# First attention, ScalarE's order: turned probability tiles rounded before the next head's first exponents, keys rounded after the normalising

**Profile.** One profiled execution on the slowest core, in us unless ns is written; L12 is line 12 of the kernel. 1 busy time (PEld: TensorE's weight loads), 2 busy tenths in 40 slices (PEclk: granted clock), 3 DMA queues, 4 the chain that ended last, 5 costly groups with the idle time before them and its releaser, 6 DMA issues. The chain is left out here.

```text
span 1643.3 us, 25443 instructions
## 1 busy us (share of the span) xinstructions
PE 1484.9 (90%) x7696; PEld 1220.5 (74%) x7696; DVE 1016.4 (62%) x2543; ACT 851.9 (52%) x2181; POOL 534.4 (33%) x465
## 2 busy tenths in 40 slices
PE   5899999999999999999967999997679899986798
PEld 3778878888788888888855888875557777764587
DVE  5666666666666666666635333344568888887543
ACT  1665555555565555555532333301578888894210
POOL 3563464534645345463220000003241313110500
PEclk9999999999999999999988999997889999997899
DMA  4010010100101001000002111002433434331000
GB/s 144 20 39 20 27 33 19 32 19 26 32 25 33 13 26 38 19 13 7 5 16 84 58 57 57 19 0 77 102 57 74 93 76 97 71 65 66 41 27 26
DMA packets 37470, 71.98 MB, mean 44 GB/s; under 512 B 4977, under 2 KB 5361, under 8 KB 36849
## 3 DMA queue, kind: packets, MB, share of 16 engines
q1 hardware_dynamic: 29664, 55.35, 11.0%
q0 software_dynamic: 7728, 15.73, 5.4%
HBM read 60.58 MB, written 10.49 MB: 43 GB/s over the span
## 5 line engine op out<-in xcount | busy, mean ns | idle before, releaser
L724 ACT ACTIVATE a_probs<-a_probs,a_least 128x128 f32<-128x128 f32 (+3 forms) x256 | 143.1, 560 | 261.8 <-DVE a_least L626 257.3
L634 DVE TENSOR_TENSOR a_probsT_lo<-a_ps_turn,a_probsT_hi 128x512 fp32r<-128x512 f32 (+3 forms) x256 | 119.2, 486 | 166.8 <-ACT a_probsT_hi L732 165.2
L377 POOL TENSOR_TENSOR a_rotated<-a_by_cos,a_by_sin 128x512 f32<-128x512 f32 x80 | 103.0, 1288 | 230.2 <-DVE a_by_sin L649 228.4
L1528 ACT ACTIVATE a_probs<-a_probs,a_least 128x128 f32<-128x128 f32 (+3 forms) x256 | 142.2, 560 | 12.3 <-DVE a_least L1431 10.0
L1431 DVE CUSTOM_DVE_ANT_0 a_probs<-a_ps_score,a_causal 128x128 f32<-128x128 f32 (+3 forms) x256 | 117.1, 486 | 41.3 <-PE a_ps_score L1319 31.9
L387 POOL TENSOR_TENSOR a_query_lo<-a_rotated,a_query_hi 128x512 fp32r<-128x512 f32 x64 | 82.9, 1295 | 167.5 <-ACT a_query_hi L744 167.5
L524 PE MATMUL a_ps_turn<-ident,a_probs 128*128 128x128 f32 x640 | 107.6, 285 | 26.5 <-ACT a_probs L780 26.5
L732 ACT CAST a_probsT_hi<-a_ps_turn 128x512 fp32r<-128x512 f32 (+3 forms) x256 | 100.6, 419 | 54.7 <-PE a_ps_turn L524 53.5
L780 ACT ACTIVATE a_probs<-a_probs,a_inverse 128x128 f32<-128x128 f32 (+3 forms) x256 | 123.0, 553 | 3.2 <-DVE a_inverse L687 1.9
L64 PE MATMUL a_ps_out<-a_wo_hi,a_attended_hi 128*128 128x512 f32 x256 | 105.3, 411 | 10.2 <-POOL a_wo_lo L371 8.0
L626 DVE CUSTOM_DVE_ANT_0 a_probs<-a_ps_score,a_causal 128x256 f32<-128x256 f32 (+2 forms) x192 | 104.2, 552 | 13.7 <-PE a_ps_score L66 7.7
(11 more groups left out here) (250 smaller groups left out, 4099.3 us busy)
## 6 DMA issues: line engine op xcount, KB each, us to landing
a_raw<-in_wq SPq DMA_DIRECT2D x36, 256.0 KB, 2.7
a_raw<-in_wo SPq DMA_DIRECT2D x36, 256.0 KB, 2.7
a_stacked_q<-a_spill_q POOLq DMA_DIRECT2D x48, 128.0 KB, 4.9
a_stacked_k<-a_spill_k POOLq DMA_DIRECT2D x24, 256.0 KB, 4.2
f_raw<-in_gate SPq DMA_DIRECT2D x14, 256.0 KB, 2.7
f_raw<-in_up SPq DMA_DIRECT2D x14, 256.0 KB, 3.0
f_raw<-in_down SPq DMA_DIRECT2D x14, 256.0 KB, 3.6
a_raw<-in_wk SPq DMA_DIRECT2D x12, 256.0 KB, 2.7
```

The costliest lines, as they stand in the source:

```text
L377: nc.gpsimd.tensor_tensor(rotated[:], by_cos[:], by_sin[:], ALU.add).then_inc(rotation_added, 1)
L634: nc.vector.tensor_tensor(probsT[1][:, t % 2, 0:w], ps_turn[:, t % 2, 0:w], probsT[0][:, t % 2, 0:w].bitcast(F32), ALU.subtract).then_inc( ...
L724: nc.scalar.activation(tile, tile, ACT.Exp, bias=least[:, slot, i:i + 1], scale=-1.0, accum_out=total[:, slot, i:i + 1]).then_inc(exp_done, 1)
L1528: nc.scalar.activation(tile, tile, ACT.Exp, bias=least[:, u % 4, i:i + 1], scale=-1.0, accum_out=total[:, u // 4 % 2, i, u % 4:u % 4 + 1]) ...
```

**Old kernel.**

| what | value |
|---|---|
| time, median of 3 runs | 1645.55 us (1643.25 to 1645.84) |
| the profiled execution: its own time, its span | 1645.24 us, 1643.3 us |
| TensorE busy, whole span | 1484.9 us, 90% |
| TensorE busy, 380 to 460 us | 77.67 of 80 us, granted clock 1.00 |
| VectorE, ScalarE, GpSimd busy, 380 to 460 us | 51.41, 44.03, 41.73 us |

**Reference program.**

```python
q = (hidden_states @ wq.T).reshape(bsz, q_len, H, HD).transpose(0, 2, 1, 3)
k = (hidden_states @ wk.T).reshape(bsz, q_len, KV, HD).transpose(0, 2, 1, 3)
v = (hidden_states @ wv.T).reshape(bsz, q_len, KV, HD).transpose(0, 2, 1, 3)
q = q * cos + _rotate_half(q) * sin
k = k * cos + _rotate_half(k) * sin
k = jnp.repeat(k, GROUPS, axis=1)
v = jnp.repeat(v, GROUPS, axis=1)
scores = jnp.einsum('bhqd,bhkd->bhqk', q, k) / math.sqrt(HD)
...
probs = jax.nn.softmax(scores.astype(jnp.float32), axis=-1).astype(dt)
attn = jnp.einsum('bhqk,bhkd->bhqd', probs, v)
attn = attn.transpose(0, 2, 1, 3).reshape(bsz, q_len, H * HD)
return attn @ wo.T
```

**Change tried.** ScalarE's list of a step is put in another order; no instruction is added or taken away, and no wait is changed. The rounding of the first two turned tiles of the present head goes before the first two exponents of the next head, and in steps 0 and 4 the rounding of the rotated keys goes behind the four normalising instructions.

```diff
             def step(g, s):
                 n = GROUP * g + s
+                if present(g, s, "attend"):
+                    round_turned(g, s, 0)
+                    round_turned(g, s, 1)
                 if present(g, s, "score"):
                     exponent(g, s, 0)
                     exponent(g, s, 1)
-                if present(g, s, "attend"):
-                    round_turned(g, s, 0)
-                    round_turned(g, s, 1)
                 side = SIDE[s] if present(g, s, SIDE[s]) else None
...
-                if side == "keys":
-                    round_rotated(g, s, "keys")
                 if present(g, s, "score"):
                     slot = (s + 1) % 2
                     act.wait_ge(total_inverted, n + 2)
                     for i in range(QT):
                         tile = probs[:, slot, SCORE_AT[i]:SCORE_AT[i + 1]]
                         nc.scalar.activation(tile, tile, ACT.Copy, scale=inverse[:, slot, i:i + 1]).then_inc(probs_ready, 1)
+                if side == "keys":
+                    round_rotated(g, s, "keys")
```

**Predicted.** TensorE was taken to set the pace, waiting 25.2 us for normalised probabilities. Step 0 was to win 12 us and step 4 4 us, together 16; 1645.5 less 16 is about 1629.5 us, range 1620 to 1638.

**Effect.** Change in run time: -1.6%.

| | before | after |
|---|---|---|
| time, median | 1644.40 us (4 runs, 1642.79 to 1645.84) | 1617.99 us (4 runs, 1615.28 to 1618.70) |
| ratio, 95% interval | | 0.9837 (0.9820 to 0.9854) |
| profiled execution: its own time, its span | 1645.24 us, 1643.3 us | 1615.28 us, 1613.5 us |
| TensorE busy, whole span | 1484.9 us | 1472.8 us |
| TensorE busy, 380 to 460 us | 77.67 us | 78.14 us |

The change saves 26.4 us. The forecast was 1629.5 us, with 1620 to 1638 as its range.

A forecast was written before the change was run, and what follows sets the result against it.

The forecast's parts named there:

- The stall, and its places: Keys steps: with the keys' rounding behind, normalising starts near 414.1, not 415.47; about 1.45 us won in each.
- step 0, 8 times 1.5, is 12 us: Step 0 of the key heads: eight TensorE waits for normalised probabilities removed, 1.5 us each, 12 us together.
- The two moves together: Keys steps: VectorE splits turned tiles without its 1.18 us wait; masks and key rotation run some 0.5 us earlier.
- What is given back: Steps 4 and 5: earlier TensorE waits longer for GpSimd's output weights; 7 times 0.6, 4 us, is kept.
- Where TensorE does not wait, the earlier splitting wins nothing.: VectorE's earlier splitting of the first turned tiles: no gain wherever TensorE has no wait.
- The way to end slower: Rounding, now first, waits 0.94 us for TensorE's turning, delaying exponents in some 60 steps: near 1684; slower by over 0.2%: 0.03.
- The range's lower end, 1620: TensorE's waits for normalised probabilities: all 25.2 us kept would give 1620.

The follow-up runs named there:

- the second trace of the kernel before: The kernel before, unchanged, profiled once more: one execution at 1650.65 us.

**Why the prediction was right in kind and too small.**

The main cause of the 26.4 us is that TensorE no longer stands still while ScalarE waits to round the keys ahead of normalising: between 30 and 800 us its wait for normalised probabilities fell from 25.2 to 2.4 us. With it went the half-clock stretches that followed some of these stalls: times in which TensorE's granted clock was 0.50 in place of 1.00, six of them behind fifteen stalls in the first trace of the kernel before, none behind a keys step after the change. With only the keys' rounding moved the kernel took 1631.2 us, with only the tiles' rounding moved 1626.6, with both 1618.0, against 1644.

**The stall, and its places.** The forecast said that ScalarE sits in front of the keys' rounding, that TensorE stands still for it, and that with the rounding moved behind, normalising can start with the inverse totals. This was right: after the change normalising starts at 396.34 us, behind a reciprocal at 396.13, and the turning follows with no wait.

**The step that failed: "step 0, 8 times 1.5, is 12 us".** This term, the gain of the stalls that the keys of step 0 cause, measured 21.4 us (the following step fell from 13.58 to 10.91 us, eight times). The forecast sized every stall by one timeline, whose stall of 1.60 us comes from a step 4, and left out two things. First, a stall costs more than the idle time listed for it. The eight stalls that step 0 causes are listed with 1.33 to 1.75 us, 13.3 us in all, and each undisturbed one cost about 0.2 us more than that: a step with 1.75 us listed took 12.87 us, and 10.92 without the stall, 1.95 us. Most of the 0.2 us is that idle time is counted from the listed end of the last product, while products in a row overlap. The last product ahead of the turning is listed with 0.28 us in both kernels; after the change the turning starts 0.12 us behind that product's start (398.41 against 398.29), so 0.16 us of each stall are hidden under it. The Trainium skill ("TensorE: Matmul & The Clock Gate", Part 2, the drain step) says that a product's last column still has to cross the array after it has entered; the rows, whose product ends are modelled, are in line with such an overlap. Listed idle time and these 0.2 us make some 15 us. Second, the other 6 us are four half-clock stretches of 1.55 us, a term that the forecast put at nothing. They come from TensorE's standing still: with six products put into each stall of the kernel before, so that the turning came as late as ever but TensorE worked meanwhile, none was left, and the kernel took 1640.2 in place of 1644.0 us.

**The two moves together.** The forecast gave the tiles' rounding about 0.5 us in each keys step. That is what it does (the step behind went from 12.85 to 12.38 us with this move alone). But none of the shorter stalls had a half-clock stretch behind it, so that this move alone was worth 17 us. Moving the keys' rounding alone also removes them and was worth 13 us; the two gains overlap, and together they are 26 us and not 30.

**What is given back.** The forecast said that TensorE would come earlier to step 6, the output projection, and wait there for GpSimd's last output-weight piece, keeping about 4 us of step 4's stalls, which fall in step 5. Undisturbed, steps 5 and 6 went from 27.1 to 26.6 us, 0.5 us kept in each of seven key heads, 3.5 us: right. But three of the waits in step 6, now 1.5 us, had a half-clock stretch behind them, and net only 1 us was kept (8 x 2.06 us won in step 5, 7 x 2.21 us lost in step 6). With one weight piece also split a step earlier, that wait was gone from step 6 in all seven key heads, and the time fell to 1598.1 us: some 20 us had lain there.

**"Where TensorE does not wait, the earlier splitting wins nothing."** No run speaks against it, but TensorE did wait for VectorE in step 3 of the first key head: 2.02 us for a mask, with a half-clock stretch behind it (11.92 us for the step). After the change that wait is 1.54 us with none, and the step is 9.55 us, 2.3 us shorter. Some 1.6 us of this are luck of the trace: the second trace of the kernel before has a wait of 1.99 us there, no stretch, and a step of 10.34 us.

**The way to end slower** (the two roundings, now first, wait for TensorE's turning and delay the exponents) did not come. In most steps the roundings do wait for it, 0.3 to 0.8 us, but behind them the first exponent still waits for its mask in every step, 0.2 to 1.7 us, so the mask sets its time as before. In this rival's sum 0.9 us in 60 steps make 1699.5 us, not 1690; its 1684 is 1699.5 less 16.

The sum: 16 us forecast; 9.4 more in the step behind the keys of step 0, 3 less in steps 5 and 6, 2.3 in step 3, and 1 elsewhere make the 25.7 us of the traces. How much of this is clock differs from execution to execution: the second trace of the kernel before, with four half-clock stretches behind its stalls in place of six, gives 23.1 us for the same part of the execution. The range's lower end, 1620, was set by the waits as the profile lists them, and so left no room for what the list does not hold: overlap and clock.

**What to carry to other kernels.**

Where one in-order engine waits ahead of work that the busiest engine needs, put the wait behind that work, even if the waiting piece is late already. Price a stall by the length of the whole step with and without it, not by the idle time listed: here 1.95 us for a listed 1.75, and 3.5 us where the clock fell behind it. Look next at who else feeds the freed engine: here another engine's chain took back 15.5 us in step 6, and moving one piece of its work a step earlier brought 20.

**What the runs showed of the hardware.**

TensorE's granted clock fell to 0.50 for a stretch behind some waits of only 1.5 to 2 us, in an engine that was otherwise busy: six and four of fifteen in two traces of the kernel before, eight of fifteen with stalls of 1.4 to 2.0 us, three of seven behind the 1.5 us waits of the changed kernel, two of seven behind the same waits with only the keys' rounding moved, and none of fifteen behind waits of 1.06 to 1.26 us. That TensorE's idleness brings them is shown by the kernel with six products added in each stall, where none of fifteen has one; which of the longer waits are hit differs from execution to execution, and no run here shows what picks them.
